# Feed-forward over three pairs of PSUM banks, first norms prepared during attention's last groups

**Profile.** One profiled execution on the slowest core, in us unless ns is written; L12 is line 12 of the kernel. 1 busy time (PEld: TensorE's weight loads), 2 busy tenths in 40 slices (PEclk: granted clock), 3 DMA queues, 4 the chain that ended last, 5 costly groups with the idle time before them and its releaser, 6 DMA issues.

```text
span 374.9 us, 9041 instructions
## 1 busy us (share of the span) xinstructions
PE 339.1 (90%) x2904; PEld 195.8 (52%) x2908; DVE 288.9 (77%) x1239; ACT 214.4 (57%) x277; POOL 186.7 (50%) x349
## 2 busy tenths in 40 slices
PE   4688899999999999999999999998999868887881
PEld 2323445556455555655654565564554346775670
DVE  6756858898889889888988888998985247767752
ACT  2400457686777778677777767776677633323310
POOL 8300123833564474355447445544334565788743
PEclk9957869999999999999999999999999969999998
DMA  4796320275165327426432641662000000110101
GB/s 140 281 295 196 106 81 11 97 259 152 59 229 147 117 100 264 117 59 228 142 117 89 237 135 31 229 178 80 3 4 6 30 0 1 31 56 28 30 29 57
DMA packets 33903, 41.74 MB, mean 111 GB/s; under 512 B 3136, under 2 KB 17472, under 8 KB 33856
## 3 DMA queue, kind: packets, MB, share of 16 engines
q1 hardware_dynamic: 33856, 41.17, 34.2%
HBM read 21.76 MB, written 18.87 MB: 108 GB/s over the span
## 4 chain that ended last, share of the span: by engine, by line
PE 71%; DVE 10%; POOL 7%; issue 6%; ACT 3%; DMA 3%; SPq 0%; POOLq 0%; DVEq 0%; ACTq 0%
PE psum L489 20%; PE psum L466 18%; PE psum L449 13%; PE psum L405 4%; PE psum L396 4%; PE psum L498 4%; DVE masked L808 3%; POOL x L1010 3%; PE psum L431 2%; PE psum L662 2%; POOL rstd L999 2%; PE psum L421 2%; DVE stats L862 2%; ACT pt L721 1%; DMA scr_k<-parts 1%
## 5 line engine op out<-in xcount | busy, mean ns | idle before, releaser
L808 DVE CUSTOM_DVE_ANT_0 masked<-psum,mask 128x384 bf16<-128x384 f32 (+3 forms) x512 | 219.4, 487 | 38.6 <-PE psum L466 33.0
L721 ACT ACTIVATE pt<-psum 128x1024 f32<-128x1024 f32 x160 | 158.2, 1022 | 56.9 <-PE psum L449 56.3
L951 POOL TENSOR_SCALAR_AFFINE_SELECT pt<-pt 128x512 f32<-128x512 f32 x128 | 79.7, 634 | 103.5 <-ACT pt L721 101.5
L466 PE MATMUL psum<-kx,qx 33*128 33x384 f32 (+3 forms) x512 | 92.9, 365 | 5.2 <-DMA kx<-scr_k 2.8
L489 PE MATMUL psum<-pt,vx 128*32 128x256 f32 (+2 forms) x1280 | 93.4, 393 | 0.3 <-POOL pt L951 0.3
L449 PE MATMUL psum<-qx,kx 35*128 35x384 f32 (+3 forms) x512 | 76.4, 346 | 1.1 <-DMA qx<-nm_T 0.8
L466 PEld LDWEIGHTS psum<-kx,qx 33*128 33x128 f32 x512 | 53.4, 192 | 44.6 <-issue 20.8
L449 PEld LDWEIGHTS psum<-qx,kx 35*128 35x128 f32 x512 | 46.4, 188 | 29.8 <-issue 14.8
L489 PEld LDWEIGHTS psum<-pt,vx 128*32 128x32 f32 x1280 | 30.5, 109 | 38.2 <-issue 24.3
L808 DVE DVE_READ_ACCUMULATOR2_ANT nm<- 128x1 f32 x512 | 42.6, 83 | 0.0
L939 POOL TENSOR_SCALAR nm_parts<-nm 128x16 fp32r<-128x16 f32 x32 | 6.6, 207 | 54.4 <-DVE nm L808 53.4
(11 more groups left out here) (62 smaller groups left out, 267.7 us busy)
## 6 DMA issues: line engine op xcount, KB each, us to landing
scr_q<-parts SPq DMA_DIRECT2D x16, 512.0 KB, 3.7
scr_k<-parts SPq DMA_DIRECT2D x16, 512.0 KB, 5.6
qx<-scr_q SPq DMA_DIRECT2D x64, 128.0 KB, 2.6
kx<-scr_k SPq DMA_DIRECT2D x64, 128.0 KB, 2.7
xa<-L_attn_x SPq DMA_DIRECT2D x8, 256.0 KB, 3.3
res<-L_attn_x SPq DMA_DIRECT2D x8, 256.0 KB, 2.9
out<-yo SPq DMA_DIRECT2D x8, 256.0 KB, 2.2
qx<-nm_T SPq DMA_DIRECT2D x64, 8.0 KB
```

Source lines behind the costliest of these rows:

```text
L466: last = pe.matmul(bank[:, col:col + width], qx[u][at:at + KM, 2 * g + hh // 2, P * i:P * i + P].bitcast(F32R), kx[u][at:at + KM, 2 * g + ...
L721: act.activation(pt[G % 2][:, 2 * s:2 * s + 2, :], pair_of("S", G, s), ACT.Exp, scale=SM_SCALE).then_inc(exp_done, 1)
L808: dve.tensor_tensor_reduce(masked[count % 4][:, 0:width], bank[:, col:col + width], mask[:, T - width:T], -1.0, 3.0e38, ALU.add, ALU.min, ...
L951: pool.affine_select(out=blocks, in_=blocks, pattern=[[0, HG], [1, P]], compare_op=ALU.is_ge, fill=0.0, base=0, channel_multiplier=-1).the ...
```

**Timings so far.**

| what | value |
| --- | --- |
| time, median of 2 | 386.65 us (378.42 and 394.89) |
| profiled execution: its time, its span | 376.63 us, 374.9 us |
| busy over the span | PE 90%, PEld 52%, DVE 77%, ACT 57%, POOL 50% |
| chain that ended last, by engine | PE 71%, DVE 10%, POOL 7%, issue 6% |
| stretch 305 to 313 us of the span | PE busy 8.00 us, granted clock 0.70 |
| stretch 345 to 353 us of the span | PE 6.89, DVE 5.92, ACT 2.28, POOL 6.52 us, granted clock 1.00 |
| rstd, GpSimd's power, 128x4 | 16 times, mean 1009 ns |
| hidden product (pt), VectorE, 128x512 | 24 times, mean 670 ns |
| zero product, TensorE (line 498) | 41 times, mean 514 ns |

**Computes.**

```python
x = L0_attn_x                          # (8, 512, 128) f32; 16 heads of 8 channels, causal
qkv = x @ w_qkv
q, k, v = split and turned to (B, H, T, D)
att = softmax(where(causal, q @ k.T / sqrt(D), -inf))
x = layernorm(x + (att @ v))           # first norm, eps 1e-05
gate, up = x @ wg.T, x @ wu.T          # wg, wu: int32 (384, 128) * (1 / 127)
h = silu(gate) * up
x = layernorm(x + h @ wd.T)            # second norm; wd: int32 (128, 384) * (1 / 127)
```

**Modification.**

- Statistics of the first norm go to a buffer with room for all batches. VectorE takes those of batches 0 to 6 after its last row maxima and before the last but one normalisation of attention. Batch 7 follows within the feed-forward.
- GpSimd makes the powers for batch 0, for batches 1 to 3 and for batches 4 to 6 in one instruction each, among the last groups' diagonals. Batch 7 has its own.
- The first norm writes in place (into `res`). VectorE scales batch 0, GpSimd the others, the first two during attention's last group.
- Gate and up of the three chunks have a pair of banks each; the transposed input has bank 6 and the down product bank 4. A chunk waits for the same chunk of the batch before.
- TensorE's order in the feed-forward is gate/up 0, gate/up 1, the next batch's transposes, the down product of the batch before, gate/up 2. Batch 0's transposes and its first two chunks stand among attention's last products, and the last output of attention is copied behind the second Silu.
- The second norm has two buffers each of `r2`, statistics and powers. VectorE does the scalings of the last batch.
- In the last but one batch, group 1 has its last maxima earlier, followed by three more zero products.

```diff
-        stats = sb("stats", [P, 2, NB, 6], F32)
-        mv = sb("mv", [P, 2, NB, 2], F32)
-        veps = sb("veps", [P, 2, NB], F32)
-        rstd = sb("rstd", [P, 2, NB], F32)
-        minus_mean = sb("minus_mean", [P, 2, NB], F32)
-        minus_half = sb("minus_half", [P, NB], F32)
-        x1 = [sb(f"x1_{c}", [P, NB, C], F32) for c in range(3)]
+
+        stats1_of = sb("stats1_of", [P, B * NB, 6], F32)
+        mv1 = sb("mv1", [P, B * NB, 2], F32)
+        veps1 = sb("veps1", [P, B * NB], F32)
+        rstd1 = sb("rstd1", [P, B * NB], F32)
+        minus_mean1 = sb("minus_mean1", [P, B * NB], F32)
+        stats2_of = [sb(f"stats2_of{u}", [P, NB, 6], F32) for u in range(2)]
+        mv2 = [sb(f"mv2{u}", [P, NB, 2], F32) for u in range(2)]
+        veps2 = [sb(f"veps2{u}", [P, NB], F32) for u in range(2)]
+        rstd2 = [sb(f"rstd2{u}", [P, NB], F32) for u in range(2)]
+        minus_mean2 = [sb(f"minus_mean2{u}", [P, NB], F32) for u in range(2)]
+        minus_half = sb("minus_half", [P, B * NB], F32)
...
+        x1_ps, y_ps = psum[:, 6, :], psum[:, 4, :]
+        last_pair = SCORE_TURNS.index(("S", GROUPS - 1, SLOTS - 2)) % 2
+        ff_ps = [(psum[:, 2 * p, :], psum[:, 2 * p + 1, :]) for p in (last_pair, 1 - last_pair)] + [(psum[:, 5, :], pv_ps)]
...
                     add_zeros(4)
                     scores(G, 4)
+                    maxima(M, 8)
+                    add_zeros(3)
                     values(V, "3")
                 else:
                     values(V, "3")
                     maxima(M, 6)
                     project_q(b + 2)
                     scores(G, 4)
-                maxima(M, 8)
-                project_k(b + 2)
+                    maxima(M, 8)
+                    project_k(b + 2)
...
+            def turn_x1(c):
+                if c < B:
+                    pe.wait_ge(x1_made, NB * c + NB)
+                    if c == 0:
+                        pe.wait_ge(nm_copied, GROUPS)
+                    else:
+                        pe.wait_ge(x1_hi_made, c)
+                        pe.wait_ge(x1_lo_made, c)
+                    transposes4(x1_ps, res[:, NB * c:NB * c + NB, :].rearrange("p n c -> p (n c)")).then_inc(x1_turned, 1)
+
+            def gate_up(c, m):
                 if c > 0:
-                    pe.wait_ge(x1_lo_made, c)
-                transposes4(psum[:, 0, :], x1[c % 3][:].rearrange("p n c -> p (n c)")).then_inc(x1_turned, 1)
-
-            def gate_up(c, u, m, first):
-                k = HC * u + m
-                if not (first and m < 2):
-                    pe.wait_ge(silu_done, HC * c + m - 1)
-                    pe.wait_ge(hid_made, HC * c + m - 1)
-                for n, (bank, full) in enumerate(((1, gate_full), (3, up_full))):
+                    pe.wait_ge(hid_made, HC * (c - 1) + m + 1)
+                elif m < 2:
+                    pe.wait_ge(exp_done, SLOTS * GROUPS - 1 + m)
+                else:
+                    pe.wait_ge(attn_made, 2 * B)
+                    pe.wait_ge(ot_copied, 2 * B)
+                for n, full in enumerate((gate_full, up_full)):
                     w = wT[:, n, P * m:P * m + P].bitcast(F32R)
-                    if m == 0 and n == 0:
-                        pe.wait_ge(x1_hi_made, c + 1)
-                    pe.matmul(psum[:, bank + k % 2, :], w, x1_hi[u][:].bitcast(F32R), start=True, stop=False)
-                    if m == 0 and n == 0:
-                        pe.wait_ge(x1_lo_made, c + 1)
-                    pe.matmul(psum[:, bank + k % 2, :], w, x1_lo[u][:].bitcast(F32R),
-                              start=False, stop=True).then_inc(full, 1)
-
-            def down(c, u, first):
+                    pe.wait_ge(x1_hi_made, c + 1)
+                    pe.matmul(ff_ps[m][n], w, x1_hi[c % 2][:].bitcast(F32R), start=True, stop=False)
+                    pe.wait_ge(x1_lo_made, c + 1)
+                    pe.matmul(ff_ps[m][n], w, x1_lo[c % 2][:].bitcast(F32R), start=False, stop=True).then_inc(full, 1)
+
+            def down(c):
                 pe.wait_ge(hid_made, HC * c + HC)
-                if not first:
+                if c == 0:
+                    pe.wait_ge(attn_made, 2 * B - 1)
+                else:
                     pe.wait_ge(r2_made, c)
                 for m in range(HC):
                     for n in range(NB):
-                        last = pe.matmul(psum[:, 5, C * n:C * n + C], hid[u][:, m, P * n:P * n + P],
+                        last = pe.matmul(y_ps[:, C * n:C * n + C], hid[c % 2][:, m, P * n:P * n + P],
                                          wT[:, 2, P * m:P * m + P], start=(m == 0 and n == 0),
                                          stop=(m == HC - 1 and n == NB - 1), skip_group_check=True)
                 last.then_inc(y_full, 1)
 
-            def ffn(c, u, first, last_one):
-                gate_up(c, u, 0, first)
-                if not first:
-                    down(c - 1, 1 - u, c == 1)
-                gate_up(c, u, 1, first)
-                if not last_one:
-                    turn_x1(c + 1, 1 - u)
-                gate_up(c, u, 2, first)
-
-            turn_x1(0, 0)
-            whole_batches(ffn)
-            down(B - 1, (B - 1) % 2, False)
+
+            G = GROUPS - 1
+            scores(G, 0)
+            values(G - 1, "0a")
+            scores(G, 1)
+            values(G - 1, "0b")
+            scores(G, 2)
+            scores(G, 3)
+            values(G - 1, "1")
+            turn_x1(0)
+            scores(G, 4)
+            turn_out(2 * B - 2)
+            values(G - 1, "3", "2")
+            values(G, "0a", "0b")
+            gate_up(0, 0)
+            values(G, "1", "3")
+            gate_up(0, 1)
+            values(G, "2")
+            turn_x1(1)
+            turn_out(2 * B - 1)
+            gate_up(0, 2)
+            for c in range(1, B):
+                gate_up(c, 0)
+                gate_up(c, 1)
+                turn_x1(c + 1)
+                down(c - 1)
+                gate_up(c, 2)
+            down(B - 1)
...
+            def copy_x1(c):
+                if c < B:
+                    act.wait_ge(x1_turned, c + 1)
+                    if c > 1:
+                        act.wait_ge(up_full, HC * c - HC)
+                    act.activation(x1_hi[c % 2][:].bitcast(F32R), x1_ps, copy).then_inc(x1_hi_made, 1)
+
+            def silu(c, m):
+                k = HC * c + m
+                act.wait_ge(gate_full, k + 1)
+                if k > 1:
+                    act.wait_ge(hid_made, k - 1)
+                act.activation(sg[k % 2][:], ff_ps[m][0], ACT.Silu, scale=W_SCALE).then_inc(silu_done, 1)
+
+            for s in range(SLOTS - 1):
+                exp_slot(GROUPS - 1, s)
+            exp_slot(GROUPS - 1, SLOTS - 1)
+            copy_x1(0)
+            silu(0, 0)
+            silu(0, 1)
+            copy_out(2 * B - 1)
+            copy_x1(1)
+            silu(0, 2)
+            for c in range(1, B):
+                silu(c, 0)
+                silu(c, 1)
+                copy_x1(c + 1)
+                silu(c, 2)
...
+            def norm1(c):
+                dve.wait_ge(rstd1_made, 1)
+                dve.wait_ge(mean1_made, 1)
+                dve.sem_inc(dve_gate, 1)
+                for n in range(NB * c, NB * c + NB):
+                    dve.tensor_scalar(res[:, n, :], res[:, n, :], minus_mean1[:, n:n + 1], rstd1[:, n:n + 1],
+                                      ALU.add, ALU.mult).then_inc(x1_made, 1)
...
+            def last_norm2(c):
+                u = c % 2
+                dve.wait_ge(rstd2_made, c + 1)
+                dve.wait_ge(mean2_made, c + 1)
+                dve.wait_ge(out_stored[u], 8 * (c - u) + 16)
+                dve.sem_inc(dve_gate, 1)
+                for n in range(NB):
+                    dve.tensor_scalar(yo[u][:, n, :], r2[u][:, n, :], minus_mean2[u][:, n:n + 1], rstd2[u][:, n:n + 1],
+                                      ALU.add, ALU.mult).then_inc(yo_made, 1)
 
             stats1(0)
             stats1(1)
+            norm1(0)
+            for c in range(2, B - 1):
+                stats1(c)
+            normalise(2 * B - 2)
+            low_x1(0)
+            hidden(0, 0)
+            hidden(0, 1)
             normalise(2 * B - 1)
-            low_x1(0, 0)
-            whole_batches(ffn)
-            residual2(B - 1, (B - 1) % 2, False)
+            low_x1(1)
+            hidden(0, 2)
+            for c in range(1, B):
+                hidden(c, 0)
+                hidden(c, 1)
+                if c == 1:
+                    stats1(B - 1)
+                low_x1(c + 1)
+                residual2(c - 1)
+                hidden(c, 2)
+            residual2(B - 1)
+            last_norm2(B - 1)
...
+            def inverse1(turn, first, last):
+                at = slice(NB * first, NB * last)
+                inverse_deviation(mv1[:, at, :], veps1[:, at], minus_mean1[:, at], rstd1[:, at], NB * last,
+                                  mv1_made, ve1_made, mean1_made, rstd1_made, turn)
+
```

(129 more changed lines are left out.)

15 lines of the change are left out of this document (removed).

**After the run.** Run time went down by 3.6%.

The kernel after takes 364.33 us (median of 11 executions, 362.32 to 382.47). The kernel before took 382.63 us (median of 10, 375.54 to 394.89). Some executions of either kernel run in a slower state at a lower granted clock; the ratio of 0.964, with a 95% interval of 0.9586 to 0.9693, leaves them out and so lies closer to 1 than the ratio of the two medians. The two profiled spans are 374.9 and 362.3 us, 12.6 us apart.

What follows compares the result with a forecast made beforehand. It took a chain through several engines, GpSimd included, to bound the feed-forward, then TensorE. About 9 us there, 4 to 5 at the seam and 1 from scalings, less small costs, made about 14: likeliest 365 us, range 359 to 376.

Steps and rivals of the forecast that it cites:

- no engine filled the old round: Feed-forward: no single engine fills the 7.58 us batch; the chain runs through GpSimd, the transposes, ScalarE and VectorE.
- the next limit: Feed-forward: TensorE limits next, with gate and up, down product and transposes together 6.1 us a batch.
- The round: Feed-forward: one batch falls from 7.58 us to 6.25 us, small gaps included.
- The 9 us forecast for this part: Feed-forward: seven batches at 6.25 us give back about 9 us.
- The end of attention: Seam to the feed-forward: batch 1's first product at 306 us instead of 310.5, 4 to 5 us less.
- VectorE's row of statistics: Seam: the statistics fill VectorE's 8.15 us of idle time, end near 298 us and delay the low part.
- the late copy of the last attention output: Seam: a new limit, since this output must pass transposes and normalisation before chunk 2; no size of its own.
- The strongest way to no gain: Seam: slow 12-column powers hold GpSimd's last diagonals, TensorE stays at the lower clock; about 380 us, no separate chance.
- VectorE's scalings of the last batch: End of the kernel: VectorE's last scalings save another 1 us.
- The wait before the last down product: End of the feed-forward: a cost of about 2 us, most of which exists before too.
- The zero products: Added zero products: a cost of up to 0.8 us.

**Why the prediction was right, and which steps were off.**

**The main cause.** The gain is the shorter round of the feed-forward, which the third bank pair and first norms that are ready early, with less work on GpSimd, give together. A batch took 7.58 us before and takes 5.92 after, and between batch 1's first product and the last residual that is 56.25 - 46.24 = 10.0 of the 12.6 us by which the span fell. The prediction said that no engine filled the old round, that the chain ran through GpSimd, TensorE, ScalarE and VectorE, and that TensorE would be the next limit. The trace after shows TensorE's chain alone: transposes, a down product of 2.68 us and twelve products of 0.23 us, with nothing of another engine between. In the stretch from 313 to 337 us TensorE is busy throughout.

**The round was put a little too long.** The prediction added the parts to 6.1 us, allowed for gaps and took 6.25. There were no gaps, and the transposes overlap the product ahead so that the chain has 0.44 us for them instead of 0.67: 5.92 us. The 9 us forecast for this part were 10.0.

**What it left out: the round needs all its parts.** The prediction credited the work taken off GpSimd and VectorE and gave the three bank pairs no term of their own; it took TensorE for the next limit once that work was gone. The runs show two more limits between 7.58 and 5.92 us that lie at nearly the same height, the bank pairs and GpSimd. With two bank pairs in the kernel after, the batch took 7.10 us and the kernel 369.3 us, since chunk 1 then waits for a hidden product that VectorE makes only behind the residual and its statistics. With three pairs but a power of 128x4 for each of batches 4 to 7, well ahead, GpSimd was busy without a gap and the batch took 7.03 us (366.2 and 367.5 us). With early statistics and joint powers alone in the kernel before, the plain batch took 7.03 us, now held by the two bank pairs; one joint power of 2.27 us in the path of its first batch and a late last batch ate the rest, and the kernel took 377.1 us against 378.9, no measurable difference. Either limit left in place keeps the round at about 7.0 us; only without both does it reach 5.92. Three bank pairs with the old order of the products in the feed-forward were not run, so what that order adds is not shown.

**The order of the products has a condition.** The new order puts the next batch's transposes ahead of the down product. With the statistics only one batch ahead this order did not give 7 us but 13.5, and the kernel took 410.3 us: TensorE stood idle for 4.9 us a batch, the granted clock behind it was 0.53, and the down product took 4.7 us. That the first norms are finished early is what makes this order possible: with a power of its own for each batch but a longer lead the batch took 7.03 us. The prediction did not name this condition, which the change meets.

**The end of attention was the step that missed.** The prediction put batch 1's first product at 306 us instead of 310.5 and took 4 to 5 us for it. It stood at 308.2, and 2.1 us were won. Of the 2.2 us that it came later than forecast, 1.3 lie in VectorE's row of statistics, which was to end near 298 us and ended at 299.3, and 0.9 behind it, where the late copy of the last attention output began only at 304.90. The early scalings of batch 0 stand in that row; they took 1.97 us, and VectorE waited 1.70 us for the power before them. The row was not the only limit there, though. TensorE ran at a granted clock of 0.50 from 293.1 to 299.9 us and was hardly earlier: with three batches' statistics fewer in the row, VectorE stood idle for 3.46 us, and the low part of batch 0 came 10.2 us behind the load of the last row maxima instead of 10.5. With the clock at 1.00 and the whole row it came at 10.5 as well. So neither limit taken away alone brings more than 0.3 us there; both together were not tried.

**The strongest way to no gain was met in part, and its price was not.** It named joint powers that take three times as long, hold GpSimd's last diagonals and leave TensorE at the lower clock for the first batches. The power of 12 columns took 2.27 us against 1.01 for four, the diagonals of the last group's slot 3 came at 298.42, right behind it, and the clock was 0.50 from 293.1 to 299.9 us. But it was back at 1.00 before batch 0's first product at 300.94, and VectorE's statistics ran beside all this and ended last. In a kernel with five more zero products where attention ends the clock stayed at 1.00 there, and from the load of the last row maxima to the end of the kernel only 0.3 us were saved. The page "TensorE: Matmul & The Clock Gate" of the Trainium skill (section "What's actually happening") says that the clock has two states and follows how busy TensorE was. The traces agree on the two states: 0.50 and 1.00 are the only values that they record. In the kernel where TensorE stood idle for 4.9 us a batch, the clock went up and down in every batch.

**The smaller terms.** VectorE's scalings of the last batch took 1.12 us where GpSimd's took 1.74, and 0.5 us came of it instead of 1. The wait before the last down product was 1.85 us (forecast about 2, and 1.53 before). The zero products were allowed 0.8 us and cost nothing visible: the last row maxima end at 286.7 us in both traces. In sum the forecast was 14 us and the spans differ by 12.6. That 365 us still met 364.3 is in part luck. The errors of the terms have different signs (10.0 for 9, 2.1 for 4 to 5, 0.5 for 1, nothing for 0.8). And 14 us less than the profiled execution's 376.63 would have been 362.6 us; the forecast said 364, and 365 for the median, with no term for the step from 362.6 to 364, and that covered the 1.4 us missing in the gain.

**What stays open.** With the old order of the products where attention ends, two executions took 362.3 and 364.5 us, as fast as the change, while the trace of another, at a lower clock, showed 3.1 us more. The worth of that interleaving is not settled.

**What to carry to other kernels.**

When a round runs through several engines, cost each closed loop of the new order by itself (bank reuse, the slowest helper engine, the operand that has to be ready) and not only the one that the present chain shows: here two loops lay at 7.0 to 7.1 us under one of 7.58. Opening only the one at 7.58 gave nothing measurable, and leaving one of the other two closed gave 5.0 and 5.4 of the 12.6 us, counted behind the noisy start. Work that is taken early must be early by more than the order of the consumer needs, and a joint operation must not stand in front of the first item it serves. And to see a gain of a few microseconds in single traces, count from a common row behind the noisy part; here the same row stood anywhere from 285.9 to 292.9 us, late where the clock at the start was low.

**What the runs showed of the hardware.**

- GpSimd's power costs 1.01 us for 128x4 and 2.27 us for 128x12. Joining three saves 0.8 us of power in 3.0, a quarter and not two thirds.
- The same kind of scaling (128x128 f32, per-partition operands) took VectorE 342 to 347 ns a piece while GpSimd was idle and 507, 668 and 702 ns while GpSimd cleared diagonals; the fourth piece, just behind the last diagonal, took 333 ns. The page "SBUF — State Buffer" of the Trainium skill (section "Terms") says that VectorE and GpSimd share a pair of ports which one of them holds for a whole instruction. The rows agree with such a wait; no run here isolates it.
- With TensorE idle for 4.9 us a batch, the products behind the gap ran slower: the down product took 4.7 us at a granted clock of 0.53 and 2.68 us at 1.00. Without such gaps the clock fell too: to 0.50 at 293.1 us in the kernel after, at 303.0 us in the kernel before, and not at all near there with five more zero products. Each of these is one trace, and a fall at one place of a single trace is not yet a property of the kernel.
